# Contexts in pairs, GpSimd's preparations in the perturbed tiles, and every W2 chunk of the last stage split, in a macaron layer on one core

**Trace summary.** One profiled execution on the slowest core, in us unless ns is written; L12 is line 12 of the kernel. 1 busy time (PEld: TensorE's weight loads), 2 busy tenths in 40 slices (PEclk: granted clock), 3 DMA queues, 4 the chain that ended last, 5 costly groups with the idle time before them and its releaser, 6 DMA issues.

```text
span 896.5 us, 24979 instructions
## 1 busy us (share of the span) xinstructions
PE 871.8 (97%) x8466; PEld 625.0 (70%) x8466; DVE 681.5 (76%) x1923; ACT 571.9 (64%) x1075; POOL 359.9 (40%) x475
## 2 busy tenths in 40 slices
PE   5999999999999999999999999999999999999997
PEld 3655565566666777777877777777876677777775
DVE  6888988855476778888777778788769777777775
ACT  3655566655456666666665666666556777787785
POOL 5455554200001124221221122222118888888884
PEclk9999999999999999999999999999999999999999
DMA  9100000000004444444433334444410000000000
GB/s 230 25 1 2 12 2 1 1 0 0 0 0 97 118 119 103 112 117 117 108 98 97 98 98 110 117 99 113 119 38 21 14 23 14 21 23 12 23 23 24
DMA packets 46799, 52.70 MB, mean 59 GB/s; under 512 B 8032, under 2 KB 25952, under 8 KB 46752
## 3 DMA queue, kind: packets, MB, share of 16 engines
q1 hardware_dynamic: 45456, 52.06, 22.4%
q10 hardware_dynamic: 1296, 0.01, 0.1%
HBM read 5.58 MB, written 4.19 MB: 11 GB/s over the span
## 4 chain that ended last, share of the span: by engine, by line
PE 88%; DVE 5%; ACT 4%; issue 1%; POOL 1%; DMA 0%; POOLq 0%; DVEq 0%; SPq 0%; ACTq 0%
PE bank L1629 14%; PE bank L1662 7%; PE bank L1640 6%; PE bank L1477 6%; PE bank L1382 6%; PE bank L1429 5%; PE bank L1384 5%; PE bank L1383 5%; PE bank L1610 5%; PE bank L1665 3%; PE bank L1545 3%; PE bank L1377 3%; PE bank L1541 2%; PE bank L1543 2%; PE bank L1542 2%; PE bank L1602 2%
## 5 line engine op out<-in xcount | busy, mean ns | idle before, releaser
L1192 DVE TENSOR_TENSOR aw<-bank,causal 128x512 f32<-128x512 f32 x256 | 159.0, 682 | 46.7 <-PE bank L1629 45.7
L1629 PEld LDWEIGHTS bank<-qf,kf 64*128 64x128 f32 x2048 | 122.6, 187 | 19.3 <-issue 6.7
L1629 PE MATMUL bank<-qf,kf 64*128 64x128 f32 x2048 | 134.7, 278 | 1.2 <-DVE kf L1242 1.0
L594 ACT COPY aw<-bank 128x512 f32<-128x512 f32 x128 | 68.7, 589 | 76.2 <-PE bank L1640 76.2
L577 ACT ACTIVATE qf<-bank 128x512 f32<-128x512 f32 x128 | 69.3, 594 | 50.7 <-PE bank L1610 50.7
L749 POOL TENSOR_TENSOR ez<-two,z 128x32 f32<-128x32 f32 x16 | 93.9, 5866 | 8.0 <-DVE z L1155 8.0
L768 POOL TENSOR_TENSOR anTl<-xnT,anTh 128x512 fp32r<-128x512 f32 x14 | 17.9, 1281 | 197.0 <-ACT anTh L616 197.0
L720 POOL TENSOR_TENSOR var_eps<-mean_var,eps_tile 128x4 f32<-128x4 f32 x48 | 10.0, 208 | 194.7 <-DVE mean_var L933 194.7
L1662 PE MATMUL bank<-aw,v_aug 128*32 128x256 f32 x1024 | 80.2, 385 | 0.0
L1429 PE MATMUL bank<-qf,w_clean 128*128 128x512 f32 x128 | 68.8, 622 | 0.0
L1640 PE MATMUL bank<-qf,kf 64*128 64x128 f32 x1024 | 68.1, 272 | 0.0
(11 more groups left out here) (245 smaller groups left out, 2167.1 us busy)
## 6 DMA issues: line engine op xcount, KB each, us to landing
qk_stack<-qk_high SPq DMA_DIRECT2D x128, 128.0 KB, 2.7
qk_stack<-qk_low SPq DMA_DIRECT2D x128, 128.0 KB, 2.7
den<-ctxT SPq DMA_DIRECT2D x32, 128.0 KB, 2.0
ctxv<-ctxT SPq DMA_DIRECT2D x32, 128.0 KB, 2.0
out_x<-x_all SPq DMA_DIRECT2D x16, 256.0 KB, 2.3
x_all<-in_L_attn_x SPq DMA_DIRECT2D x7, 512.0 KB, 6.9
x_all<-in_L_attn_x SPq DMA_DIRECT2D x2, 256.0 KB, 5.2
w_clean<-in_L_ffn_W SPq DMA_DIRECT2D x2, 256.0 KB, 5.4
```

The costliest lines, as they stand in the source:

```text
L594: nc.scalar.copy(aw[g % 2][:, :, e, :, P:S], CROSS_BANK[e][:, :].rearrange("p (b y t) -> p b y t", b=NSEQ, y=2)).then_inc(cross_ready, 1)
L1192: V.tensor_tensor(blocks, DIAG_BANK[b][e][:, :].rearrange("p (y k t) -> p y k t", y=2, k=2), causal[:, :].unsqueeze(1).unsqueeze(1).to_bro ...
L1629: last = mm(DIAG_BANK[b][e][:, at:at + P], k[rows, cols], q[rows, cols], start=True, stop=True)
```

**Starting point.**

| what | before |
|---|---|
| time, median of 3 | 899.06 us (898.92 to 899.57) |
| profiled execution, its time and its span | 898.77 us, 896.5 us |
| busy share of the span: PE, DVE, ACT, POOL | 97%, 76%, 64%, 40% |
| attention, 500 to 600 us: busy us of PE, DVE, ACT, POOL | 99.61, 79.22, 63.28, 22.93 |
| last stage, 760 to 840 us: the same | 79.50, 61.05, 61.89, 68.22 |
| clean stage, 60 to 100 us: the same | 39.33, 34.46, 24.71, 21.23 |
| perturbed stage, 180 to 220 us: the same | 40.00, 20.86, 20.74, 1.82 |
| granted TensorE clock | 1.00 in every stretch |

**Reference program.**

```python
# ffn(h): probs = softmax(norm(h)*gamma+beta @ Wr + br); experts clean or perturbed
#   (the 5% largest |w| scaled by 0.2, the 5% smallest by 1.8, same for W1, b1, W2, b2)
y = gelu(h @ W1s + b1s) @ W2s + b2s;  out = sum_e probs_e * y_e
# attention, 16 heads of 8 channels, 64 features each, chunks of 128 tokens:
qp, kp = relu(q @ proj), relu(k @ proj)
aw = (qp @ kp.T) * tril                       # inside the chunk
out = (qp @ kv_state + aw @ v) / (qp @ k_state + aw.sum(-1) + 1e-6)
x = x + 0.5*ffn(ln(x));  x = x + attn(ln(x)) @ Wout.T + bout;  x = x + 0.5*ffn(ln(x))
```

**Modification.**

- Attention: the contexts of groups 0 and 1 are computed together behind the scores of group 2, those of groups 2 and 3 behind the scores of the next tile's group 0. `aw` has three buffers, one shared by groups 1 and 3. Both q and k projections of the tile ahead stand in front of group 0's features, q's into the context bank; values, output projection and transposes stand in front of group 2's features. VectorE's and ScalarE's order follows, with the reciprocals two and two at groups 2 and 3.
- SyncE: two stacks before the placing transfers and two behind, instead of all four behind.
- GpSimd: constants and preparations for the attention go from the clean bodies 3 to 9 to the time after the clean stage.
- Last stage: chunks 0 and 4 are split too, but for the first tile.

```diff
--- before.py
+++ after.py
@@ -208,7 +208,8 @@
         qk_part = [sb("qk_high", [P, 2, T], F32R), sb("qk_low", [P, 2, T], F32R)]
 
         qk_stack = sb("qk_stack", [P, 2, GROUPS, T], F32R)
-        aw = [sb(f"aw{i}", [P, NSEQ, 2, 2, AW]) for i in range(2)]
+        aw_odd = sb("aw_odd", [P, NSEQ, 2, 2, AW])
+        aw = [sb("aw_zero", [P, NSEQ, 2, 2, AW]), aw_odd, sb("aw_two", [P, NSEQ, 2, 2, AW]), aw_odd]
         ctxT = [sb(f"ctxT{i}", [P, T]) for i in range(2)]
         ctxv = sb("ctxv", [P, T])
         den = sb("den", [P, T])
@@ -218,7 +219,12 @@
 
         hidh = [qk_stack[:, 0, g, :] for g in range(GROUPS)]
         hidl = [qk_stack[:, 1, g, :] for g in range(GROUPS)]
-        HIGH_ACT, HIGH_DVE, LOW_POOL, LOW_DVE = (1, 2, 3, 5, 6, 7), (), (1, 7), (2, 3, 5, 6)
+        WHOLE, LOW_POOL, LOW_DVE = (0, 4), (1, 7), (0, 2, 3, 4, 5, 6)
+
+        def split_count(u, k, some, first):
+
+            skipped = sum(1 for w in WHOLE if w in some and (w < k or not first))
+            return len(some) * u + some.index(k) + 1 - skipped
 
         bk = [bank(f"bank{i}") for i in range(8)]
         X_BANK = bk[7]
...
@@ -235,7 +241,8 @@
         DIAG_BANK = [[bk[2], bk[3]], [bk[0], bk[1]]]
         CROSS_BANK = [bk[4], bk[5]]
         Q_BANK, KEY_BANK = [bk[0], bk[4]], [bk[1], bk[5]]
-        JOB_BANK = bk[2]
+        JOB_BANK, WOUT_BANK = bk[2], bk[3]
+        AW_FREED = (-1, 0, 0, 1)
         PH_BANK = [bk[0], bk[1], bk[2], bk[4]]
         PY_BANK, PTOK_BANK = bk[3], bk[6]
         C_BANK = bk[6]
@@ -420,10 +427,12 @@
                 stack(0, g, True)
 
             def tile_moves(i, first=False):
+                stack(i + 1, 0)
+                stack(i + 1, 1)
                 if not first:
                     place(i - 1)
-                for g in range(GROUPS):
-                    stack(i + 1, g)
+                stack(i + 1, 2)
+                stack(i + 1, 3)
 
             tile_moves(0, first=True)
             with sp.Fori(1, NT - 1) as i:
...
@@ -479,7 +488,7 @@
                         act.wait_ge(hid_used, K2 * t + FC)
                         nc.scalar.activation(yT[0][:, :], Y_BANK[0][:, :], ACT.Identity,
                                              bias=b2c[0][:, 0:1]).then_inc(y_ready, 1)
-                    if k in HIGH_ACT:
+                    if not (first and k in WHOLE):
                         act.wait_ge(hid_ready, K2 * t + k + 1)
                         nc.scalar.copy(hidh[k % 4], hid[k % 4][:, :]).then_inc(high_act, 1)
                     if k == 5 and not last:
...
@@ -589,9 +598,9 @@
 
                 for e in range(2):
                     act.wait_ge(cross_psum, 2 * (GROUPS * i + g) + e + 1)
-                    if e == 0 and not (first and g < 2):
-                        act.wait_ge(aw_used, GROUPS * i + g - 1)
-                    nc.scalar.copy(aw[g % 2][:, :, e, :, P:S],
+                    if e == 0 and not first or e == 0 and g == 3:
+                        act.wait_ge(aw_used, SETS * i + AW_FREED[g])
+                    nc.scalar.copy(aw[g][:, :, e, :, P:S],
                                    CROSS_BANK[e][:, :].rearrange("p (b y t) -> p b y t", b=NSEQ, y=2)).then_inc(cross_ready, 1)
 
             def qk_high(i, a, src=X_BANK):
...
@@ -617,19 +626,24 @@
 
             def attn_body(i, after, first=False, second=False, before_last=False, last=False):
                 for g in range(GROUPS):
+                    if g == 0 and not (first or last):
+                        qk_high(i + 1, 0, C_BANK)
                     if g < 3:
                         features(i, g + 1, first)
                     elif not last:
                         features(i + 1, 0, False)
+                    if g == 0 and not (first or last):
+                        qk_high(i + 1, 1)
                     if first and g == 1:
                         normalise(NT + 2, 2)
                     if g == 2 and not last:
                         rows_copied(i + NT + 2, xnTh if before_last else anTh)
                     if g == 3 and not (before_last or last):
                         normalise(i + NT + 3, after)
-                    if g < 2 and not last:
-                        qk_high(i + 1, g)
                     cross_copied(i, g, first)
+                    if g == 0 and first:
+                        qk_high(i + 1, 0, C_BANK)
+                        qk_high(i + 1, 1)
                     if g == 0 and not first:
                         ctx_copy(i - 1, 1, second)
                     if g == 2:
...
@@ -818,29 +829,7 @@
             matrix_scaled(0, w1)
             clean_body(2)
             matrix_scaled(1, w2)
...
-            clean_body(9)
-            pool.wait_ge(setup_copied, 4)
-            nc.gpsimd.tensor_tensor(wqk_l[:, :, :], wqk_t[:, :, :], wqk_h[:, :, :].bitcast(F32),
-                                    ALU.subtract).then_inc(feat_w_ready, 1)
-            with pool.Fori(10, NT - 1) as i:
+            with pool.Fori(3, NT - 1) as i:
                 clean_body(i)
 
             pool.wait_ge(bias_step, 4 + 2 * (FC + 1))
@@ -869,6 +858,21 @@
             bias_perturbed(slice(FC, FC + 1), b2c[0], b2c[1], changed(C) - 1)
             nc.gpsimd.memset(zeros[:, :], 0.0).then_inc(b_ready, 1)
 
+            pool.wait_ge(proj_loaded, 16 * N_PROJ)
+            nc.gpsimd.tensor_copy(proj_parts[:, :], proj_copies[:, :].bitcast(F32)).then_inc(proj_rounded, 1)
+            pool.wait_ge(proj_rounded, 1)
+            nc.gpsimd.tensor_tensor(proj_copies[:, :], proj_copies[:, :].bitcast(F32), proj_parts[:, :].bitcast(F32),
+                                    ALU.subtract).then_inc(feat_w_ready, 1)
+            pool.wait_ge(setup_copied, 4)
+            nc.gpsimd.tensor_tensor(wqk_l[:, :, :], wqk_t[:, :, :], wqk_h[:, :, :].bitcast(F32),
+                                    ALU.subtract).then_inc(feat_w_ready, 1)
+            for v in v_aug:
+                nc.gpsimd.memset(v[:, :, :], 0.0).then_inc(late_step, 1)
+            attention_constants()
+            pool.wait_ge(late_loaded, 16 * N_LATE)
...
@@ -1154,28 +1152,25 @@
                 step(V.tensor_reduce(zmax[:, :], z[:, :, :], AX_X, ALU.max))
                 V.tensor_tensor(z[:, :, :], z[:, :, :], zmax[:, :].unsqueeze(2).to_broadcast([P, SUB, E]),
                                 ALU.subtract).then_inc(z_ready, 1)
-                if 2 in LOW_DVE:
-                    hid_low(u, 2)
+                hid_low(u, 2, first)
                 if not last:
                     normalise(n + 1, following)
                 if not first:
                     add_expert(t - 1, 1, u - 1)
-                hid_low(u, 3)
-                if 4 in HIGH_DVE:
-                    hid_high(u, 4)
-                    hid_low(u, 4)
+                hid_low(u, 3, first)
+                if not first:
+                    hid_low(u, 4, first)
                 if first:
                     attn_finished(NT - 2, NT - 2)
                     ctx_reciprocal(NT - 1, range(SUB))
                     ctx_multiplied(NT - 1, SUB * NT)
-                hid_low(u, 5)
+                hid_low(u, 5, first)
                 if not last:
                     if odd:
                         split_xnT(n + 1)
                     else:
                         split_xnT(n + 1, anTh, anTl)
-                if 6 in LOW_DVE:
-                    hid_low(u, 6)
+                hid_low(u, 6, first)
                 probabilities(t, ez[:, :, :])
                 add_expert(t, 0, u)
                 if first:
...
@@ -1186,9 +1181,9 @@
                 for b in range(NSEQ):
                     for e in range(2):
                         dve.wait_ge(diag_psum, 4 * (GROUPS * i + g) + 2 * b + e + 1)
-                        if b == 0 and e == 0 and not (first and g < 2):
-                            dve.wait_ge(aw_used, GROUPS * i + g - 1)
-                        blocks = aw[g % 2][:, b, e, :, :].rearrange("p y (k t) -> p y k t", t=P)[:, :, 0:3:2, :]
+                        if b == 0 and e == 0 and (g == 3 or not first):
+                            dve.wait_ge(aw_used, SETS * i + AW_FREED[g])
+                        blocks = aw[g][:, b, e, :, :].rearrange("p y (k t) -> p y k t", t=P)[:, :, 0:3:2, :]
                         V.tensor_tensor(blocks, DIAG_BANK[b][e][:, :].rearrange("p (y k t) -> p y k t", y=2, k=2),
                                         causal[:, :].unsqueeze(1).unsqueeze(1).to_broadcast([P, 2, 2, P]),
                                         ALU.mult).then_inc(diag_ready, 1)
@@ -1244,27 +1239,29 @@
             def attn_body(i, par, after, first=False, second=False, before_last=False, last=False):
 
                 for g in range(GROUPS):
-                    if g == 1 and not last:
+                    if g == 0 and not (first or last):
+                        qk_low(i + 1, 0, C_BANK)
+                    if g == 2 and not last:
                         values(i + 1, 1 - par)
+                    if g == 2 and not (first or second):
```

(164 more changed lines are left out.)

40 lines of the change are left out of this document (8 added, 32 removed).

**Forecast.** TensorE, busy 98% and more in the attention and last stages, was taken to bound the kernel nearly everywhere the change acts. 899.1 - 5.5 (attention) - 3 (last stage) - 1 (clean stage) = 889.5; predicted 890 us, range 881 to 899.

**After the run.** Faster: a run takes 1.3% less time than it did.

The changed kernel takes 887.49 us (median of 4 runs, 886.92 to 888.15) against 899.32 us before: ratio 0.987, 95% interval 0.985 to 0.989, or 11.8 us less. The prediction was 890 us.

The account below looks back on a forecast made before the run.

Parts of the forecast that it names:

- TensorE's slots set the time: Attention and last stages: TensorE, busy 98% and more, bounds the kernel, so savings are counted in its slots.
- Last stage: two chunks per tile from 0.86 to 0.69 us: Last stage, W2: splitting two chunks in 15 tiles saves 5.1 us, counted as 3 because ScalarE at times comes late.
- Attention: about 0.45 us per tile saved by fewer change-overs: Attention: pairing saves 0.3 us, grouped projections and values perhaps 0.15; net 0.35 us less per tile, 5.5 over 16.
- a wait of 0.17 us that three more groups can have: Attention, diagonal scores directly behind features: 2.23 us instead of 2.06, waiting on two ReLUs; three more groups can have it.
- Clean stage: less contention, perhaps 1 us: Clean stage: GpSimd work moved to the perturbed tiles is off the path; less contention may give 1 us.
- The strongest way to the other side: Attention groups 0 and 3: VectorE's key features 0.5 us late each; ScalarE's casts eat last stage's saving; about 903 us; slower 0.14.

**Why the prediction was right, and where its sizes were off.**

The forecast was 890 us, made of 5.5 us from the attention, 3 from the last stage and 1 from the clean stage; 887.49 was measured, 11.8 us less than before. The range of 881 to 899 held it. The cause of the outcome is three nearly independent savings on a TensorE that is never idle for long: with each part put alone into the kernel before, the attention's new order gave 5.2 us, the split chunks 4.5 us, the moved preparations 2.7 us, together 12.3. (The sum of the forecast gives 889.6, not the 889.5 written there; nothing hangs on it.)

- *TensorE's slots set the time.* Right. In the steady attention and in the last stage TensorE stays 99% busy before and after, and in the last stage each tile got shorter by just what its slots say. In the attention the busy time also holds waits (see the attention below).
- *Last stage: two chunks per tile from 0.86 to 0.69 us, 5.1 us in all, cut to 3 for a ScalarE that comes late.* The slots were right and the deduction was not, so this term was too small. The chunk measured 0.69 us, the tile went from 13.69 to 13.36 us, and ScalarE, 70.94 of 80 us busy against 61.89, was not late in the steady tiles. The 5.1 us is not reached mainly because the second tile of the stage became 0.55 us longer (14.29 against 13.74 us): up to the last tile the stage is 3.65 us shorter in the whole change and 4.19 us with the split alone, where the kernel's time fell by 4.5 us.
- *Attention: about 0.45 us per tile saved by fewer change-overs, little of it given back, 5.5 us in all.* The net was near, but by luck: both its terms were too small, and the errors cancelled. Fewer changes between the 64-row steps, the 128-row steps and the 32-column contexts saved 1.23 us per tile, in the contexts (0.43, of which 0.15 a wait that is gone), the projections, values and transposes (0.55) and the features (0.25). The Trainium skill, page "TensorEngine Tiling (Array Packing)", section "Key Properties", says that changing the tiling mode drains TensorE; shorter steps wherever two of a kind stand together agree, though no run here changed the number of changes alone. Against it, features now stand directly ahead of the scores in all four groups, and the diagonal scores take 8.43 us per tile instead of 7.73. That was named as a wait of 0.17 us that three more groups can have, 0.51 us, of which the forecast counted about 0.10; it came as 0.70. It is a wait for the ReLUs: with the two ReLUs over half the columns they took 7.71 us and the kernel 877.8 us, and in the one group that kept its length VectorE starts the ReLU late, behind two reciprocals and the low part of q. Net 0.47 us per steady tile (24.69 to 24.22 on average); over 16 tiles that would be 7.5 us. The stage gained 4.74, because its ends gave some back: in the first tiles TensorE waits 1.17 us for VectorE's masks and 1.05 us for a key ReLU, where before it waited 0.80 us there; the last tile was not read apart.
- *The order of the transfers was not priced.* With all four stacks again behind the placing transfers the kernel took 890.19 us, 2.7 more. With them there, the paired order of the contexts leaves ScalarE's next high part of q waiting for the last stack in three early tiles (1.16 to 1.28 us each), and two stacks ahead of the placing remove that.
- *Clean stage: less contention, perhaps 1 us.* The mechanism was right and the size wrong, the largest miss: moving the preparations alone gave 2.7 us. GpSimd's preparations made VectorE's normalising instruction wait for the end of a GpSimd instruction (1.54 us instead of 0.34 beside a memset of 1.91), and TensorE's transposes waited for that. Moving them took 4.06 us off the clean stage, some 0.4 of it by two VectorE instructions that moved along, and gave 1.2 us back in the perturbed stage, where a 2.67 us subtraction on GpSimd holds up a VectorE cast (2.57 us) that TensorE needs. With a memset of the same size in each of 12 clean bodies of the changed kernel it took 895.84 us, 8.4 more.
- *The strongest way to the other side, key features late behind the reciprocals.* It exists, but at one group only and small: in the steady tiles the profile records TensorE idle for 0.18 to 0.27 us per tile at group 0. It was feared at 0.5 us at two groups.

What stays open: how much of the 1.23 us each kind of change-over carries, why some issues of SyncE take twice or three times as long as the others, and why the second tile of the last stage became longer by 0.55 us only where the attention's part and the split are together (13.81 us with the split alone, 13.78 with the attention alone).

**What to carry to other kernels.**

On a full TensorE, count what one step costs from its start to the start of the next, once between unlike neighbours and once between like ones: 0.1 us per neighbour was worth 1.2 us in a 24.7 us tile. When steps are put together, ask at once which wait the removed step was hiding; here the projections had covered the ReLUs, and 0.7 us of the 1.2 was lost again. GpSimd work that is off the path by its own waits can still cost through VectorE: look for VectorE instructions that end with a GpSimd instruction, and put such work where VectorE has idle time that TensorE does not wait for.

**What was not expected of the hardware.**

- A GpSimd instruction delays a VectorE instruction until its own end, also when it only writes: 0.34 us became 1.54 beside a 1.91 us memset. One such memset per clean body made eight of twelve bodies 0.8 us longer or more, and the four others no longer at all: there it started just as VectorE's instructions ended, and took 2.68 us itself.
- A step on TensorE is cheaper by about 0.1 us for each like neighbour: the values step took 1.09 us between unlike steps and 0.99 with the output projection behind it, and that one, now with the transposes behind it, 0.89 instead of 1.09.
- Some SyncE issues of a 128 KB transfer took 1.0 to 1.9 us instead of 0.61, at most 1.92 in the kernel before, 1.84 in the changed one and 1.71 in the one with all stacks behind the placing, nearly all of them before 371 us in the trace. They cost time only where the tile's transfers had no slack for them.
